# Pool's low-part subtractions issued in two or three parts each

## The chip, the cores and the metric

The kernel runs on one core of a Trainium2 chip. The metric is the device time of one execution in microseconds, from a handful of runs; beside it stands one profiled execution, from which all rows below come. The engines are named as the profile names them: PE is the matrix engine, ACT the scalar engine, DVE the vector engine, Pool (POOL) the GpSimd engine, SP the queue that issues most DMAs.

## The reference

The reference is one transformer layer on 32 batches of 56 tokens of 128 channels, all in fp32: cross attention to a context of 1500 rows, then a mixture of eight experts with a shared one. Cut to what matters here:

```python
x = x + xattn(layernorm(x), ctx, Wq, Wk, Wv, Wo, bo)     # 16 heads of 64, context 1500 x 128
# sim = q @ k.T * scale; attn = softmax(sim); out = attn @ v; out @ Wo.T + bo
h = layernorm(x)
shared = silu(h @ sg.T) * (h @ su.T) @ sd.T
probs = softmax(h @ gate_w.T); topw, topi = top_k(probs, 2); topw = topw / topw.sum()
x = x + shared + sum_over_experts(topw * ffn_e(h))        # 8 experts, hidden width 352
```

## The kernel before

The weights of the queries and keys are multiplied once (G), so the scores of a batch are one product of A (128 channels by 896 rows, 16 heads by 56 tokens) with the transposed context, and likewise Fw joins the value and output weights. To reach fp32 accuracy from PE's faster format, each operand is kept as a rounded high part and a low part, low = value minus high, and each product is three matmuls: high by high, high by low, low by high.

The attention runs over pairs of batches, `PAIRS` = 16. A pair has `STEPS` = 14 steps, seven tiles of 128 score rows for each of its two batches (u = 0 and 1); n is the step in the pair, i = n % 7 the tile in its batch. Every engine has its own program of steps, laid out by `turns`, and they meet in semaphores alone; within an engine everything runs in the order written.

In a step PE turns the last tile's probabilities (12 transposes in three banks, line 665), makes three score blocks of 128x500 with three matmuls each (627 to 629), and adds a few chunks of the value product (648 to 650); in some steps it also projects the next pair's A (680) and makes the output product (692). DVE takes the maxima of the scores (1101, 1105), subtracts to make `pT_lo`, the low part of the turned probabilities, in three blocks (1078), and makes the reciprocals of the row sums (1088, 1090). ACT makes the exponentials (929) and `pT_hi` (943). Pool scales the probabilities in three thirds of 500 columns (553) and splits the next operands into parts.

Pool's splits stand ahead of the scaling in its step: at i = 0 `ctxT_hi`, at i = 1 `ctxT_lo`, at i = 2 `A_hi` and `A_lo` (all for the next batch), at i = 3 `ctx_hi` and at i = 4 `ctx_lo` (for this batch). High parts are written by `round_hi` (404), low parts by `rest_lo` (407), a subtraction with two inputs in SBUF. `ctxT` and `ctx` arrive in the same buffer, `raw`; SP loads the next one when `raw_free` says that the last low part is done. PE waits for `ctxT_split` and `A_split` at the first tile of a batch, and for `ctx_split` at chunk 0 of the value product, where it is placed by `PV_AT`: at i = 4 or later, chunk 0 comes at i = 5 and so needs `ctx_lo` of i = 4.

Beside its main work DVE runs short chains for the rows that are through attention, cut into places 0 to 3 of each step (`beside`). In steps 8 to 13 `normalise_row` handles the pair before, and Pool joins it at n = 10 with `deviation` (464, 466). In steps 0 to 7 `route` handles the pair before that one: it picks the two best experts of 112 rows, on tiles of 8 columns. Three of its instructions have two SBUF inputs: `best` (1186) at n = 1, place 2, `rest` (1196) at n = 2, place 2, and `best` again (1203) at n = 3, place 1. Place 2 lies between DVE's subtractions for bank 1 and bank 2 of `pT_lo`, and PE may overwrite a bank of turned probabilities only when its `pT_lo` is done (`lo_done`).

Of the kernel before, what the change touches and what calls it, by code (L numbers as in the profile page):

```python
# [18 lines left out]
B, NQ, D, M = 32, 56, 128, 1500  # L19
SCALE = DH ** -0.5  # L20
EPS = 1e-5
ROWS = HEADS * NQ
TILES = ROWS // P
KP, KC = 125, 12
QUADS, CQ = 3, 4
THIRD = M // 3
# [43 lines left out]
def build_kernel(nc, x_tok, ctx, ctxT, wq, wk, wv, woT, bo, gate_wT, guT, dT, out):  # L70
    with ExitStack() as st:
        def sb(stack, name, shape, dt=F32):
            return stack.enter_context(nc.sbuf_tensor(name, shape, dt))
# [4 lines left out]
        def sem(name):  # L78
            return st.enter_context(nc.semaphore(name))
# [29 lines left out]
        ctxT_hi, ctxT_lo, ctx_hi, ctx_lo, A_hi, A_lo = ([None, None] for _ in range(6))  # L109


        with ExitStack() as early:
# [5 lines left out]
            raw = sb(early, "raw", [P, KC * D])  # L118
# [80 lines left out]
        ctxT_split, ctx_split, A_split = sem("ctxT_split"), sem("ctx_split"), sem("A_split")  # L199
# [47 lines left out]
        def first(k):  # L247
            return isinstance(k, int) and k == 0
# [4 lines left out]
        def no_next(k):  # L253
            return isinstance(k, int) and k >= PAIRS - 1
# [10 lines left out]
        def after_two(k):  # L265
            return not (isinstance(k, int) and k < 2)
# [129 lines left out]
        def _(pool):  # L396
            def held(sem, value):

                if not isinstance(value, int) or value > 0:
                    pool.wait_ge(sem, value)  # L400
                    pool.sem_inc(pool_held, 1)

            def round_hi(out, in_):
                nc.gpsimd.tensor_scalar(out, in_, 1.0, 1.0, ALU.mult, ALU.mult).then_inc(pool_hi, 1)

            def rest_lo(out, in_, hi):
                return nc.gpsimd.tensor_tensor(out, in_, hi.bitcast(F32), ALU.subtract)  # L407


            def split_T_hi(b, u, loads):  # L410
                pool.wait_ge(raw_loaded, 16 * loads)
                held(s_ready, 3 * TILES * (b - 1))
                round_hi(ctxT_hi[u][:], raw[:, 0:M])

            def split_T_lo(u, his):
                pool.wait_ge(pool_hi, his)
                rest_lo(ctxT_lo[u][:], raw[:, 0:M], ctxT_hi[u][:]).then_inc(ctxT_split, 1)

            def split_A(k, u, his):
                pool.wait_ge(A_copied, AEV * k + AEV)  # L420
                held(s_ready, 3 * TILES * (2 * k + u - 1))
                src = A_raw[:, u, :, :].rearrange("p h q -> p (h q)")
                round_hi(A_hi[u][:], src)
                pool.wait_ge(pool_hi, his)
                rest_lo(A_lo[u][:], src, A_hi[u][:]).then_inc(A_split, 1)

            nc.gpsimd.memset(eps[:], EPS).then_inc(eps_ready, 1)
            nc.gpsimd.memset(ident[:], 0.0).then_inc(ident_zero, 1)
# [20 lines left out]
            for j in range(AEV):  # L449
                pool.wait_ge(A_copied, j + 1)  # L450
                heads = slice(j * HPE, j * HPE + HPE)
                rows = slice(j * HPE * NQ, (j + 1) * HPE * NQ)
# [3 lines left out]
            def residual(q):  # L456
                pool.wait_ge(res_loaded, 16 * q + 16)
                pool.wait_ge(loaded_rows, 32)
                nc.gpsimd.tensor_tensor(x_res[:], x_res[:], bo_rows[:], ALU.add).then_inc(res_ready, 1)

            def deviation(q):
                held(r_var_ready, q + 1)
                for n in range(NEWTON):
                    nc.gpsimd.tensor_scalar(r_term[:], r_rstd[:], r_rstd[:, 0:1], r_half[:, 0:1], ALU.mult, ALU.mult).then_inc(r_term_made, 1)
                    held(r_term_made, NEWTON * q + n + 1)
                    nc.gpsimd.tensor_scalar(r_rstd[:], r_term[:], 1.5, r_rstd[:, 0:1], ALU.add, ALU.mult).then_inc(r_rstd_ready, 1)
                    held(r_rstd_ready, NEWTON * q + n + 1)

            def second_row(q):

                if isinstance(q, int) and q == 0:
                    pool.wait_ge(tables_ready, 6)
                held(x2_ready, q + 1)
                nc.gpsimd.tensor_copy(xw[:, 1, 0:D], xw[:, 0, 0:D]).then_inc(ids_copied, 1)
                nc.gpsimd.tensor_copy(xw[:, :, IDCOL:IDCOL + 1].bitcast(I32), ids[:, :, bass.ds(q, 1)]).then_inc(ids_copied, 1)

            def keep(q):
                held(x2T_copied, q + 1)
                nc.gpsimd.tensor_copy(xnT[:, slot(q)], x2T[:]).then_inc(x2T_kept, 1)

            def scatter(q):
                pool.wait_ge(xs_cleared, 32 * (TQ + 1))
                pool.wait_ge(ids_copied, 2 * q + 2)
                pool.wait_ge(weights_ready, q + 1)
                held(slots_ready, q + 1)
                for c in range(2):
                    pool.indirect_dma_start(out=xs_dram, out_offset=bass.IndirectOffsetOnAxis(ap=slot_at[:, c:c + 1], axis=0),
                                            in_=xw[:, c, :], in_offset=None).then_inc(xs_sent, 16)
# [12 lines left out]
            def x2_round(n, r):  # L501
                nc.gpsimd.tensor_scalar(x2_hi[:, r], xnT[:, r], 1.0, 1.0, ALU.mult, ALU.mult).then_inc(x2_rounded, 1)

            def x2_rest(n, r):
                pool.wait_ge(x2_rounded, n + 1)
                nc.gpsimd.tensor_tensor(x2_lo[:, r], xnT[:, r], x2_hi[:, r].bitcast(F32), ALU.subtract).then_inc(x2_split, 1)

            def step(k, n):
                u, i = n // TILES, n % TILES
                b, nu = 2 * k + u, 1 - u  # L510
                if n == 8 and after_two(k):
                    scatter(k - 2)
                if n == 5 and not first(k):
                    residual(k - 1)
                if n == 12 and not first(k):
                    second_row(k - 1)
                if n == 13 and not first(k):
                    keep(k - 1)
                if no_next(k) and n == STEPS - 2:
                    pool.wait_ge(A_made, AEV * PAIRS)  # L520
                    pool.wait_ge(x2T_kept, PAIRS - 2)
                    x2_round(0, slice(0, (PAIRS - 2) * PT))
                if no_next(k) and n == STEPS - 1:
                    x2_rest(0, slice(0, (PAIRS - 2) * PT))
                last_batch = no_next(k) and u == 1
                his = 3 * b + 1 if not last_batch else 3 * b - 1
                loads = 2 * b + 1 if not last_batch else 2 * b
                if not last_batch:
                    if i == 0:
                        split_T_hi(b + 1, nu, loads + 1)  # L530
                    if i == 1:
                        split_T_lo(nu, his + 1)
                        pool.wait_ge(ctxT_split, b + 2)
                        pool.sem_inc(raw_free, 1)
                    if i == 2:
                        split_A(k + u, nu, his + 2)
                if i == 3:
                    pool.wait_ge(raw_loaded, 16 * (loads + 2))
                    held(pv_done, 2 * b - 2)
                    round_hi(ctx_hi[u][:], raw[0:KP, :].rearrange("p (c d) -> p c d", c=KC))  # L540
                if i == 4:
                    pool.wait_ge(pool_hi, his + 3)
                    rest_lo(ctx_lo[u][:], raw[0:KP, :].rearrange("p (c d) -> p c d", c=KC), ctx_hi[u][:]).then_inc(ctx_split, 1)
                    pool.wait_ge(ctx_split, b + 1)
                    pool.sem_inc(raw_free, 1)
                if n == 10 and not first(k):
                    deviation(k - 1)
                g = k * STEPS + n
                held(rec_done, g + 1)
                pr = probs[n % 2]  # L550
                for t in range(3):
                    c = slice(t * THIRD, t * THIRD + THIRD)
                    nc.gpsimd.tensor_scalar(pr[:, c], pr[:, c], rec_sum[:, n % 2:n % 2 + 1], 1.0, ALU.mult, ALU.mult).then_inc(norm_done, 1)  # L553
# [49 lines left out]
            for r in range(SL):  # L603
# [3 lines left out]
                    in_=y_sb[r % YB][:], in_offset=None).then_inc(y_sent[r % YB], 16)  # L607
# [418 lines left out]
        def _(dve):  # L1026
# [54 lines left out]
            def sums(k, n):  # L1081

                exists, g, _, _ = tile_of(k, n, 1)
                if not exists:
                    return
                u = (n - 1) % 2
                dve.wait_ge(exp_done, 3 * g + 3)
                nc.vector.tensor_reduce(row_sum, part_sum[:, u, :], AX.X, ALU.add).then_inc(sum_done, 1)
                dve.wait_ge(sum_done, g + 1)
                nc.vector.reciprocal(rec_sum[:, u:u + 1], row_sum).then_inc(rec_done, 1)  # L1090
# [283 lines left out]
```

## Time and profile before

| what | value |
|---|---|
| runs | 1578.96, 1584.84, 1584.31 us; median 1584.31 us |
| the profiled execution, its own time | 1580.35 us |
| its span, first to last instruction | 1578.5 us |
| mean granted clock of PE | 0.977 |
| busy: PE, DVE, Pool, ACT | 95%, 76%, 63%, 61% |

The span is 1.85 us less than the time of the same execution. PE is busy nearly all the time, so the time is what PE does, what it waits for, and how fast its clock is; the other engines matter where PE waits for them. A busy PE is not PE at its peak: the ends of matmuls are modelled, so starts are the firmer reading.

### The profile page before, as it was taken

To read this page: it belongs to the slowest core of one execution; us is meant where nothing else is said; L and a number is where in the kernel's file an instruction comes from. 1 tells how busy PE (TensorE), PEld (TensorE's weight loads), DVE (VectorE), ACT (ScalarE), POOL (GpSimd) and SP (SyncE) were. 2 spreads that over 40 slices of the span, in tenths; PEclk is the share of its full clock that TensorE was granted. 3 is DMA by queue.
4 is the path that set the end of the run, shared out by engine and by line. 5 is a ranking of instruction groups with operands and counts; after the bars stand their busy time and mean duration, and the time that the engine had idled before them with its cause. 6 is when DMAs were issued, how large, how long until landed. Compare 5 with 4: busy or idle time off the path is not lost.

```text
span 1578.5 us, 31318 instructions
## 1 busy us (share of the span) xinstructions
PE 1505.5 (95%) x8962; PEld 1352.4 (86%) x8962; DVE 1194.5 (76%) x2800; ACT 955.3 (61%) x2397; POOL 998.9 (63%) x1140
## 2 busy tenths in 40 slices
PE   8999999999999999999999999999999999997897
PEld 6889888888989888888989888888989898887797
DVE  6786877878786877878787877878787877874777
ACT  3766666655665656655665656566656666655474
POOL 4676667676666757676666757676665657667342
PEclk9999999999999999999999999999999999998899
DMA  8555111101110111101110111100110101112123
GB/s 160 81 102 85 55 40 46 39 25 39 45 39 22 42 39 45 39 25 39 45 39 22 42 39 45 39 28 37 45 39 28 39 37 45 40 64 98 28 66 101
DMA packets 67377, 77.78 MB, mean 49 GB/s; under 512 B 19392, under 2 KB 57008, under 8 KB 67328
## 3 DMA queue, kind: packets, MB, share of 16 engines
q1 hardware_dynamic: 65184, 73.01, 16.9%
q0 software_dynamic: 2144, 4.16, 0.8%
q8 instruction: 25, 0.41, 0.1%
q14 instruction: 24, 0.20, 0.1%
HBM read 63.24 MB, written 13.91 MB: 49 GB/s over the span
## 4 chain that ended last, share of the span: by engine, by line
PE 74%; DVE 9%; POOL 8%; issue 6%; ACT 1%; DMA 1%; POOLq 0%; DVEq 0%; SPq 0%; ACTq 0%
PE turned L665 14%; PE S L627 8%; PE Ups L648 8%; PE S L629 8%; PE S L628 7%; PE Ups L650 7%; PE Ups L649 7%; PE misc L680 3%; PE misc L692 3%; POOL ctx_lo L407 3%; POOL probs L553 3%; DVE r_best L1186 3%; DVE pT_lo L1078 2%; DVE small L1101 2%; PE Ups L823 2%
## 5 line engine op out<-in xcount | busy, mean ns | idle before, releaser
L929 ACT ACTIVATE probs<-S,small 128x500 f32<-128x500 f32 x672 | 450.1, 674 | 469.0 <-DVE small L1105 469.0
L553 POOL TENSOR_SCALAR probs<-probs,small 128x500 f32<-128x500 f32 x672 | 447.8, 683 | 447.8 <-DVE small L1090 434.6
L1078 DVE TENSOR_TENSOR pT_lo<-turned,pT_hi 125x512 fp32r<-125x512 f32 x672 | 452.0, 684 | 180.3 <-ACT pT_hi L943 179.1
L1101 DVE TENSOR_REDUCE small<-S 128x1 f32<-128x500 f32 x672 | 451.2, 677 | 121.0 <-PE S L629 118.1
L943 ACT ACTIVATE pT_hi<-turned 125x512 fp32r<-125x512 f32 x672 | 378.6, 601 | 67.6 <-PE turned L665 64.7
L665 PEld LDWEIGHTS turned<-ident,probs 128*125 128x125 f32 x2688 | 329.5, 187 | 51.4 <-issue 38.7
L665 PE MATMUL turned<-ident,probs 128*125 128x128 f32 x2688 | 339.0, 274 | 34.8 <-DVE pT_lo L1078 34.8
L648 PE MATMUL Ups<-pT_hi,ctx_hi 125*128 125x512 f32 (+1 forms) x768 | 285.8, 372 | 8.1 <-POOL ctx_lo L407 4.1
L627 PE MATMUL S<-ctxT_hi,A_hi 128*128 128x500 f32 x672 | 287.1, 427 | 1.7 <-POOL A_lo L407 1.7
L650 PE MATMUL Ups<-pT_hi,ctx_lo 125*128 125x512 f32 (+1 forms) x768 | 281.3, 366 | 0.0
L649 PE MATMUL Ups<-pT_lo,ctx_hi 125*128 125x512 f32 (+1 forms) x768 | 280.3, 365 | 0.0
L629 PE MATMUL S<-ctxT_hi,A_lo 128*128 128x500 f32 x672 | 268.5, 399 | 0.0
L628 PE MATMUL S<-ctxT_lo,A_hi 128*128 128x500 f32 x672 | 266.8, 397 | 0.0
L648 PEld LDWEIGHTS Ups<-pT_hi,ctx_hi 125*128 125x128 f32 x768 | 146.4, 191 | 34.2 <-issue 14.5
L649 PEld LDWEIGHTS Ups<-pT_lo,ctx_hi 125*128 125x128 f32 x768 | 147.0, 191 | 19.5
L650 PEld LDWEIGHTS Ups<-pT_hi,ctx_lo 125*128 125x128 f32 x768 | 145.5, 189 | 17.3
L629 PEld LDWEIGHTS S<-ctxT_hi,A_lo 128*128 128x128 f32 x672 | 130.3, 194 | 27.0
L627 PEld LDWEIGHTS S<-ctxT_hi,A_hi 128*128 128x128 f32 x672 | 130.3, 194 | 20.4 <-issue 1.9
L628 PEld LDWEIGHTS S<-ctxT_lo,A_hi 128*128 128x128 f32 x672 | 130.9, 195 | 17.8
L929 ACT ACTIVATION_READ_ACCUMULATOR probs<-S,small 128x1 f32 x672 | 133.3, 198 | 0.0
L407 POOL TENSOR_TENSOR ctx_lo<-raw,ctx_hi 125x1536 fp32r<-125x1536 f32 x32 | 111.5, 3486 | 0.0
L407 POOL TENSOR_TENSOR ctxT_lo<-raw,ctxT_hi 128x1500 fp32r<-128x1500 f32 x32 | 108.9, 3403 | 0.4
(192 smaller groups left out, 1564.4 us busy)
## 6 DMA issues: line engine op xcount, KB each, us to landing
raw<-ctxT SPq DMA_DIRECT2D x32, 750.0 KB
raw<-ctx SPq DMA_DIRECT2D x32, 750.0 KB
x_by_rank<-template SPq DMA_DIRECT2D x14, 516.0 KB, 9.5
gu_raw<-guT SPq DMA_DIRECT2D x9, 352.0 KB, 4.8
xs<-x_by_rank SPq DMA_DIRECT2D x35, 65.0 KB, 1.9
d_raw<-dT SPq DMA_DIRECT2D x9, 192.0 KB, 4.8
y_back<-y_by_choice SPq DMA_DIRECT2D x4, 256.0 KB, 3.9
x_res<-x_tok SPq DMA_DIRECT2D x16, 56.0 KB, 7.4
```

The lines of the kernel that those rows point to most:

```text
L553: nc.gpsimd.tensor_scalar(pr[:, c], pr[:, c], rec_sum[:, n % 2:n % 2 + 1], 1.0, ALU.mult, ALU.mult).then_inc(norm_done, 1)
L627: nc.tensor.matmul(out, A_hi[u][:, r], ctxT_hi[u][:, c], start=True, stop=False)
L628: nc.tensor.matmul(out, A_hi[u][:, r], ctxT_lo[u][:, c], start=False, stop=False)
L629: nc.tensor.matmul(out, A_lo[u][:, r], ctxT_hi[u][:, c], start=False, stop=True).then_inc(s_ready, 1)
L648: nc.tensor.matmul(out, ctx_hi[u][:, c, :], pT_hi[half][:, c, :], start=(c == 0), stop=False)
L649: nc.tensor.matmul(out, ctx_hi[u][:, c, :], pT_lo[half][:, c, :], start=False, stop=False)
L650: mm = nc.tensor.matmul(out, ctx_lo[u][:, c, :], pT_hi[half][:, c, :], start=False, stop=(c == KC - 1))
L665: mm = nc.tensor.transpose(turned[q][0:KP, j, :], probs[(n - 1) % 2][:, c:c + KP], ident[:])
L929: nc.scalar.activation(probs[n % 2][:, t * THIRD:t * THIRD + THIRD], S[:, t, 0:THIRD], ACT.Exp, bias=neg_max[:, n % 2:n % 2 + 1], accum_ou ...
L943: nc.scalar.activation(pT_hi[half][:, q * CQ:q * CQ + CQ, place * P:place * P + P], turned[q][0:KP, :, :], ACT.Copy).then_inc(hi_done, 1)
L1078: nc.vector.tensor_tensor(pT_lo[half][:, c, r], turned[q][0:KP, :, :], pT_hi[half][:, c, r].bitcast(F32), ALU.subtract).then_inc(lo_done, 1)
L1101: nc.vector.tensor_reduce(part_max[:, t:t + 1], S[:, t, 0:THIRD], AX.X, ALU.max).then_inc(pmax_done, 1)
```

## The change

`rest_lo` is called for parts of its operands, one after the other, with the semaphore on the last part alone. `ctxT_lo` (128x1500) is made in three parts of 500 columns, `A_lo` (128x896) in two of 448, `ctx_lo` (125x1536) in three of 512. Who waits for what, the order of the steps and all other work stay as they are; the first batch's `A_lo`, already in four parts, stays too.

```diff
+            def rest_parts(out, in_, hi, parts):
+                for p in parts:
+                    ins = rest_lo(out(p), in_(p), hi(p))
+                return ins
...
             def split_T_lo(u, his):
                 pool.wait_ge(pool_hi, his)
-                rest_lo(ctxT_lo[u][:], raw[:, 0:M], ctxT_hi[u][:]).then_inc(ctxT_split, 1)
+                thirds = [slice(t * THIRD, t * THIRD + THIRD) for t in range(3)]
+                rest_parts(lambda c: ctxT_lo[u][:, c], lambda c: raw[:, c], lambda c: ctxT_hi[u][:, c], thirds).then_inc(ctxT_split, 1)
...
-                rest_lo(A_lo[u][:], src, A_hi[u][:]).then_inc(A_split, 1)
+                halves = [slice(0, ROWS // 2), slice(ROWS // 2, ROWS)]
+                rest_parts(lambda c: A_lo[u][:, c], lambda c: src[:, c], lambda c: A_hi[u][:, c], halves).then_inc(A_split, 1)
...
-                    rest_lo(ctx_lo[u][:], raw[0:KP, :].rearrange("p (c d) -> p c d", c=KC), ctx_hi[u][:]).then_inc(ctx_split, 1)
+                    rows = raw[0:KP, :].rearrange("p (c d) -> p c d", c=KC)
+                    quads = [slice(c * CQ, c * CQ + CQ) for c in range(QUADS)]
+                    rest_parts(lambda c: ctx_lo[u][:, c, :], lambda c: rows[:, c, :], lambda c: ctx_hi[u][:, c, :], quads).then_inc(ctx_split, 1)
```

## Rows read from the trace of the kernel before

**Rows 1.** The page, part 1: busy us, share of the span, instructions.
```profile
PE 1505.5 (95%) x8962; PEld 1352.4 (86%) x8962; DVE 1194.5 (76%) x2800; ACT 955.3 (61%) x2397; POOL 998.9 (63%) x1140
```

**Rows 2.** Who waited for whom, whole span: total us, times, longest us.
```profile
PE turned L665 <- DVE pT_lo L1078: 34.8, 29, 2.1
...
POOL ctx_hi L404 <- DMA raw<-ctx: 4.4, 4, 1.5
...
PE Ups L648 <- POOL ctx_lo L407: 4.1, 13, 0.5
```

**Rows 3.** Timeline of PE, steps 1 and 2: start, length, idle before in brackets.
```profile
639.35 1.04 PE L665 MATMUL turned<-ident,probs 128*125 128x128 f32 x8
642.54 0.67 PE L665 MATMUL turned<-ident,probs 128*125 128x128 f32 x4 [2.15 <-DVE pT_lo L1078]
...
650.06 0.67 PE L665 MATMUL turned<-ident,probs 128*125 128x128 f32 x4 [0.26 <-DVE pT_lo L1078]
```

**Rows 4.** Timeline of DVE in the same steps.
```profile
638.89 2.91 DVE L1186 SCALAR_TENSOR_TENSOR r_best<-r_prob,tops,prefer 112x8 f32<-112x8 f32 x1
...
648.04 1.27 DVE L1196 SCALAR_TENSOR_TENSOR r_rest<-sel,r_prob 112x8 f32<-112x8 f32 x1
```

**Rows 5.** Timeline of Pool, steps 11 of one pair, 1 and 2 of the next.
```profile
617.04 3.49 POOL L407 TENSOR_TENSOR ctx_lo<-raw,ctx_hi 125x1536 fp32r<-125x1536 f32 x1
620.96 2.00 POOL L553 TENSOR_SCALAR probs<-probs,small 128x500 f32<-128x500 f32 x3 [0.43 <-POOL ctx_lo L407]
...
638.38 3.39 POOL L407 TENSOR_TENSOR ctxT_lo<-raw,ctxT_hi 128x1500 fp32r<-128x1500 f32 x1
644.19 2.00 POOL L553 TENSOR_SCALAR probs<-probs,small 128x500 f32<-128x500 f32 x3 [2.42 <-DVE small L1090]
...
647.17 2.11 POOL L407 TENSOR_TENSOR A_lo<-A_raw,A_hi 128x896 fp32r<-128x896 f32 x1
```

**Rows 6.** Line 1186 over the whole span: shortest, median, longest ns.
```profile
L1186 DVE SCALAR_TENSOR_TENSOR r_best<-r_prob,tops,prefer x16: 370/2885/2931, 196.8 to 1460.5; 112x8 f32<-112x8 f32 x16
```

**Rows 7.** Busy time by stretch: us, busy by engine, granted clock, DMA share, GB/s.
```profile
643.50:646.92 3.42, 3.42 (x10) 2.81 (x9) 2.21 (x7) 0.35 (x1) 2.73 (x4) 0.50 0.29 111
```

**Rows 8.** The same view, from one line 1186 to the next.
```profile
196.75:284.13 87.38, 84.56 (x508) 75.77 (x507) 66.90 (x159) 54.21 (x138) 58.38 (x67) 1.00 0.11 39
284.13:372.79 88.66, 85.98 (x508) 76.95 (x507) 68.49 (x160) 54.22 (x138) 58.26 (x67) 0.98 0.11 37
...
1082.10:1168.65 86.55, 84.17 (x508) 75.70 (x507) 67.00 (x159) 54.32 (x138) 58.21 (x67) 1.00 0.11 38
...
1257.27:1345.98 88.71, 85.94 (x508) 77.00 (x507) 68.28 (x159) 54.03 (x138) 58.20 (x67) 0.98 0.11 37
```

**Rows 9.** Pool's groups by shape: count, busy us, mean ns, idle before.
```profile
L407 POOL TENSOR_TENSOR ctx_lo<-raw,ctx_hi 125x1536 fp32r<-125x1536 f32 x32 | 111.5, 3486 | 0.0
L407 POOL TENSOR_TENSOR ctxT_lo<-raw,ctxT_hi 128x1500 fp32r<-128x1500 f32 x32 | 108.9, 3403 | 0.4
L407 POOL TENSOR_TENSOR A_lo<-A_raw,A_hi 128x896 fp32r<-128x896 f32 x31 | 65.4, 2109 | 2.6
...
L407 POOL TENSOR_TENSOR A_lo<-A_raw,A_hi 128x224 fp32r<-128x224 f32 x4 | 2.6, 660 | 0.5 <-ACT A_raw L872 0.3 <-POOL ctxT_lo L407 0.2
```

**Rows 10.** Timelines of Pool and DVE: Pool instructions back to back, DVE between.
```profile
208.19 1.34 POOL L553 TENSOR_SCALAR probs<-probs,small 128x500 f32<-128x500 f32 x2
...
208.50 0.38 DVE L1203 SCALAR_TENSOR_TENSOR r_best<-r_rest,tops,prefer 112x8 f32<-112x8 f32 x1
...
1460.20 1.72 POOL L493 TENSOR_TENSOR gu_lo<-gu_raw,gu_hi 128x704 fp32r<-128x704 f32 x1
1461.87 1.00 POOL L498 TENSOR_TENSOR d_both<-d_raw,d_both 128x384 fp32r<-128x384 f32 x1
...
1460.54 1.39 DVE L1186 SCALAR_TENSOR_TENSOR r_best<-r_prob,tops,prefer 112x8 f32<-112x8 f32 x1
```

**Rows 11.** Timeline of PE in step 11, at chunk 0 of the values.
```profile
620.68 0.49 PE L648 MATMUL Ups<-pT_hi,ctx_hi 125*128 125x512 f32 x1 [0.41 <-POOL ctx_lo L407]
```

## The prediction

> **What bounds the kernel now.** The page's busy table comes first: PE is busy 95% of the span [rows 1], so only what PE waits for, and its clock, can be worth much. Next come the waits of PE. One is large: the transposes of line 665 waited 34.8 us in 29 cases for `pT_lo`, made by DVE [rows 2]. The other that touches this change is small: 4.1 us in 13 cases for `ctx_lo`, made by Pool.
>
> The timeline of PE shows where the first lies. In step 1 the last four transposes start at 642.54, 2.15 us after PE ran dry; in step 2 they wait another 0.26 us [rows 3]. Going to DVE's timeline at that place, the reader sees what held `pT_lo`: line 1186, an operation on 8 columns, lies ahead of it and lasts from 638.89 to 641.80; in step 2 line 1196 lasts 1.27 us [rows 4]. That is no time for 8 columns, so DVE was kept waiting inside the instruction. Pool's timeline says by what: `ctxT_lo` ran from 638.38 to 641.77, and line 1186 ended 0.03 us later; `A_lo` ran from 647.17 to 649.28, and line 1196 ended at 649.31 [rows 5]. When nothing long runs on Pool, line 1186 takes 370 ns; its median over 16 is 2885 [rows 6], and 14 of the 16 are of that long kind.
>
> The stall costs more than itself. From 643.50 to 646.92, right after PE's 2.15 us of idling, its granted clock is 0.50 [rows 7], the lower of its two levels. The stretches from one line 1186 to the next, a pair of batches each, show the price: 88.7 us with a clock of 0.98, and 86.55 and 87.38 us in two pairs where the clock stayed at 1.00 although the stall was there [rows 8]. Of the 14 long stalls, 12 are followed by such a drop (the first and the last whole such pair stand there).
>
> **The change part by part.** *Price of a cut.* `A_lo` takes 2109 ns at 896 columns and 660 at 224 [rows 9]: 2.16 ns a column and 177 ns fixed. The same line gives 3411 ns at 1500, where 3403 was measured. So a part of 500 columns takes 177 + 500 x 2.15 = 1.25 us, one of 448 takes 1.14 us and one of 512 takes 1.28 us. Each extra instruction costs Pool 0.15 to 0.18 us (the lower end if it overlaps its forerunner by some 0.03 us, as Pool's instructions in a row do: the second of [rows 10] starts at 1461.87, before 1460.20 + 1.72). In all 32 x 2 + 31 + 32 x 2 = 159 more instructions, 24 to 29 us more of Pool's time, nearly all of it in gaps where Pool waits for DVE.
>
> *What comes sooner.* Line 1186 starts 0.51 us after `ctxT_lo` [rows 4, 5]. If DVE gets in at the end of the first part, it waits 1.25 - 0.51 = 0.74 us and lasts 0.76 instead of 2.89: 2.12 us sooner. `pT_lo` and the transposes behind it follow directly, so PE's gap of 2.15 shrinks to about 0.03. That is 14 x 2.12 = 29.7 us.
>
> Whether DVE gets in between two Pool instructions decides this. Line 1203 at 208.50 started while the first of two back-to-back scalings (208.19 to 209.53) ran and ended at 208.88, in the middle of the two. Line 1186 at 1460.54 ended at 1461.93, at the end of one Pool subtraction, and the next had started at 1461.87 [rows 10]. So it does get in, also between two subtractions, and Pool's next was not visibly longer.
>
> *The clock.* If the gap goes, nothing is left there that lowered the clock: the 0.26 us of step 2 and the 0.41 us of step 11 are followed by no drop. A pair would fall from 88.65 towards 86.55, 2.1 us, in 12 pairs. But in the pair of 86.55 the second wait, in step 2, had gone as well, because line 1196 met `A_hi` rather than `A_lo`. After the change it may meet `A_hi`, or the first or second half of `A_lo`, where it waits at most 1.14 us. Bounds: 1.7 us a pair if that wait stays (half of the 3.4 us at half clock), 2.1 if it goes. I take 1.9, in the middle, since after the change both engines come earlier in step 2 and which comes first is within 0.3 us: 12 x 1.9 = 22.8 us.
>
> *What comes later.* In step 11 Pool is late already: `ctx_lo` ends at 620.53 and PE starts chunk 0 at 620.68 after 0.41 us of idling [rows 5, 11]. Two more instructions put 0.30 to 0.36 us straight onto PE: with some 15 such pairs 4.5 to 5.4 us, taken as 5. The other splits have cover. Step 1: `ctxT_lo` ended at 641.77 and Pool's next scaling began at 644.19, since DVE's reciprocal was late [rows 5]. With DVE 2.1 us sooner, that reciprocal comes about when the longer `ctxT_lo` ends (642.1); the scaling may then start some 0.4 us after the end, as it did behind `ctx_lo` (0.43). PE turns those tiles only after nine score matmuls and twelve of the values, some 4 us of work, and 0.7 us of scaling serve its first bank, so over 1 us of cover is left; without it each 0.3 us would cost 14 x 0.3 = 4 us. `A_lo` and `ctxT_lo` are wanted several steps later, and `raw` comes free 0.3 us later for a load that held Pool up in 4 cases in the whole run [rows 2]. These three are set at nothing, bounds -1 to +4 us together.
>
> *Sum*, against the profiled execution: 1580.35 - 29.7 - 22.8 + 5 = 1532.9 us. That execution stands 0.25% below the median of the three runs (1584.31), and what separates runs may be how many pairs drop the clock, so I leave the sum as the forecast of the median: **1533 us**, own range 1524 to 1545.
>
> **The rivals.** *DVE doesn't get in* (the change doesn't do what it says, and the kernel gets slower). If Pool's next part always takes the port before DVE's waiting instruction, line 1186 waits for all three parts: 14 x 0.33 = 4.6 us more, line 1196 adds 12 x 0.15 = 1.8, step 11 adds 5, and nothing is gained: 1592 us. It decides at one point, the first part's end. For it: Pool's instructions overlap by some 0.03 us, so there is no empty moment between them. Against it: both cases of [rows 10]. Chance 0.06. The Trainium skill bears on this rival: in "GPSIMD Engine Reference", section 2.1, it says that consecutive Pool instructions are no barrier, each of Pool's cores going on to the next as soon as its own share is done, and in "SBUF — State Buffer", section "Who interferes with whom", that whichever engine issues first holds the shared port for its whole instruction. Taken together they would let a Pool that runs on without pause keep DVE out, the 1592 us; [rows 10] speak against that reading.
>
> *The clock still drops.* If what lowers it is not the gap but the thin stretch of transposes around it, the 22.8 us shrink to the second wait alone, some 2: 1554 us. For it: two of 14 stalls brought no drop, so the gap alone doesn't decide. Against it: the same transposes stand in every step, with no drop elsewhere. Chance 0.09.
>
> *The drop moves to step 11.* PE's gap there grows to about 0.75 us; if that brings a drop in each of 15 pairs at 1.7 us, 25 us are given back: 1558 us. The trace has no gap between 0.6 and 2.1 us in these pairs to tell. Chance 0.06.
>
> *Another engine takes over.* DVE has 67 to 68 us of work in a pair and Pool 58 [rows 8]; a new pair of about 85 us leaves both room, but steps 1 to 3 hold DVE's long chains, and half of the gain could stop there: 1557 us. Chance 0.05.
>
> **How the numbers follow.** Forecast 0.74, DVE kept out 0.06, clock still drops 0.09, drop moves 0.06, another engine 0.05. The range runs from 1523, the lower end of the terms, to 1558, which takes in the three partial cases; outside are the kept-out case and the forecast's tails. A measurement of this kernel tells about 0.5% (8 us) from no change. Faster by more than that is every case but the first: 0.94 less 0.01 for mishaps, 0.93; within 0.5%: 0.03; slower: 0.04, most of the 1592 us.
>
> **What would show it.** Right: line 1186 at about 0.76 us; PE's wait for `pT_lo` at line 665 down from 34.8 to under 8 us; the stretch from one line 1186 to the next near 85 us with clock 1.00; the mean clock up from 0.977 towards 0.99; `ctxT_lo` in parts of 1.25 us; PE's wait for `ctx_lo` up from 4.1 to about 9 us. Wrong: line 1186 at 2.9 us or more (DVE kept out); pairs with clock 0.98 and a short line 1186 (the clock had another cause); or a gap of PE of over 0.5 us at a new place in steps 1 to 3 (another engine).

## The result, and the profile after

| what | before | after |
|---|---|---|
| median of the runs, us | 1583.99 (four runs) | 1538.04 (four runs, 1536.96 to 1539.27) |
| the profiled execution, its own time | 1580.35 | 1537.88 |
| its span | 1578.5 | 1535.9 |
| mean granted clock of PE | 0.977 | 0.990 |

After over before is 0.9717, with a 95% interval of 0.9695 to 0.9738: the kernel after is 2.8% faster, 45.95 us by the medians and 42.5 by the two profiled executions. The forecast was 1533, its range 1523 to 1558. In the kernel after, every line behind the new helper has moved down: 1186 is now 1196, 1196 is 1206, 1210 is 1220, 665 is 675, 627 to 629 are 637 to 639, 648 is 658, 553 is 563, and 1078 is 1088.

The page of the kernel after, part 1, as in [rows 1]: Pool has 159 instructions more and 23.0 us more busy time, so a cut costs it 0.145 us.

```profile
PE 1487.3 (97%) x8962; PEld 1336.8 (87%) x8962; DVE 1163.2 (76%) x2800; ACT 953.7 (62%) x2397; POOL 1021.9 (67%) x1299
```

The waits of the kernel after, as in [rows 2] (total us, times, longest): the large wait has gone, and the two small ones have grown.

```profile
PE turned L675 <- DVE pT_lo L1088: 1.4, 2, 1.2
...
POOL ctx_hi L404 <- DMA raw<-ctx: 23.7, 29, 1.6
...
PE Ups L658 <- POOL ctx_lo L407: 11.3, 15, 0.8
```

The line of `best` over the whole span of the kernel after, as in [rows 6] (shortest, median, longest ns), and then `rest` likewise:

```profile
L1196 DVE SCALAR_TENSOR_TENSOR r_best<-r_prob,tops,prefer x16: 347/776/1372, 195.9 to 1416.2; 112x8 f32<-112x8 f32 x16
```
```profile
L1206 DVE SCALAR_TENSOR_TENSOR r_rest<-sel,r_prob x16: 168/775/783, 201.6 to 1419.4; 112x8 f32<-112x8 f32 x16
```

The timelines of the kernel after in steps 1 and 2 of one pair: Pool, then DVE, then PE, each from its own answer.

```profile
622.23 3.70 POOL L407 TENSOR_TENSOR ctxT_lo<-raw,ctxT_hi 128x500 fp32r<-128x500 f32 x3
626.29 2.00 POOL L563 TENSOR_SCALAR probs<-probs,small 128x500 f32<-128x500 f32 x3 [0.36 <-POOL ctxT_lo L407]
628.26 0.94 POOL L404 TENSOR_SCALAR A_hi<-A_raw 128x896 fp32r<-128x896 f32 x1
629.28 2.24 POOL L407 TENSOR_TENSOR A_lo<-A_raw,A_hi 128x448 fp32r<-128x448 f32 x2
```
```profile
622.74 0.77 DVE L1196 SCALAR_TENSOR_TENSOR r_best<-r_prob,tops,prefer 112x8 f32<-112x8 f32 x1
...
628.43 0.78 DVE L1206 SCALAR_TENSOR_TENSOR r_rest<-sel,r_prob 112x8 f32<-112x8 f32 x1
```
```profile
623.21 1.72 PE L675 MATMUL turned<-ident,probs 128*125 128x128 f32 x12
```

`best` starts 0.51 us after Pool's three parts of `ctxT_lo`, as in [rows 4, 5], and ends at 623.51: 1.28 us into Pool's 3.70, which is just behind the end of the first part (1.25 us by the prediction). PE's twelve transposes follow each other without the 2.15 us of [rows 3]. `rest` starts inside `A_hi` and ends at 629.21, as `A_hi` does.

From one line 1196 to the next in the kernel after, as in [rows 8], and then the loop from 200 to 1368 us as one stretch (us, busy by engine, granted clock, DMA share, GB/s): these two pairs take 85.22 and 85.55 us, and the loop runs at full clock throughout.

```profile
537.52:622.74 85.22, 84.38 (x508) 75.78 (x507) 65.95 (x159) 54.09 (x138) 59.64 (x77) 1.00 0.11 39
622.74:708.29 85.55, 84.69 (x508) 75.94 (x507) 66.32 (x160) 54.10 (x138) 59.66 (x77) 1.00 0.11 39
200.00:1368.00 1168.00, 1156.76 (x6944) 1038.82 (x6943) 904.61 (x2169) 740.13 (x1876) 812.41 (x1038) 1.00 0.11 38
```

**Where the time came from, and where some was lost.** The length of a step is read from its first score matmul to the next step's. Its medians over eleven pairs differ in four of the 14 steps only:

| step | before | after | difference |
|---|---|---|---|
| 1 (the stall) | 7.79 | 5.68 | -2.11 |
| 2 (clock, second wait) | 7.52 | 5.70 | -1.82 |
| 11 and 12 (`ctx_lo`) | 5.55 + 6.16 | 5.61 + 6.71 | +0.61 |
| the pair | 88.64 | 85.32 | -3.32 |

Pool makes `ctx_lo` in its step 11, and chunk 0, which waits for it, stands in PE's step 12: what the prediction calls the gap in step 11 is in the table's step 12. The loss comes together over steps 8 to 12. There the chain of waits of the kernel after runs through a transfer (start us, us, what):

```profile
666.99 3.71 POOL ctxT_lo L407 x3
670.77 8.47 DMA raw<-ctx
...
686.19 3.73 POOL ctx_lo L407 x3
690.06 0.50 PE Ups L658
```

Pool's timeline of the kernel before in these steps, then that of the kernel after, shows what this transfer held up:

```profile
687.10 3.43 POOL L407 TENSOR_TENSOR ctxT_lo<-raw,ctxT_hi 128x1500 fp32r<-128x1500 f32 x1
...
697.03 2.00 POOL L553 TENSOR_SCALAR probs<-probs,small 128x500 f32<-128x500 f32 x3 [0.33 <-DVE small L1090]
699.00 1.47 POOL L404 TENSOR_SCALAR ctx_hi<-raw 125x1536 fp32r<-125x1536 f32 x1
...
705.64 3.50 POOL L407 TENSOR_TENSOR ctx_lo<-raw,ctx_hi 125x1536 fp32r<-125x1536 f32 x1
```
```profile
666.99 3.70 POOL L407 TENSOR_TENSOR ctxT_lo<-raw,ctxT_hi 128x500 fp32r<-128x500 f32 x3
...
679.50 1.48 POOL L404 TENSOR_SCALAR ctx_hi<-raw 125x1536 fp32r<-125x1536 f32 x1 [0.58 <-DMA raw<-ctx]
...
686.15 3.76 POOL L407 TENSOR_TENSOR ctx_lo<-raw,ctx_hi 125x512 fp32r<-125x512 f32 x3
```

Before, `ctx_hi` began as soon as the scaling ahead of it ended and waited for nothing; 11.90 us lie between the starts of `ctxT_lo` and `ctx_hi`. After, `raw` comes free 0.27 us later, so SP issues the load later, and `ctx_hi` waits for it: 12.51 us here, 0.27 of the difference from the later issue and 0.34 from a load that in this pair is used 8.73 us after its issue, where before it was 8.39. Over the pairs the start of `ctx_hi` shifts by a median of 0.34 us. The load had hardly any room before either: the median from its issue to the start of `ctx_hi` is 8.40 us before and 8.44 after. What `ctx_hi` loses, `ctx_lo` loses, and it adds its own two cuts; PE at chunk 0 waits for the sum. The gap of PE there, in this pair:

```profile
690.06 0.50 PE L658 MATMUL Ups<-pT_hi,ctx_hi 125*128 125x512 f32 x1 [0.83 <-POOL ctx_lo L407]
```

### The profile page after: what moved, and what is told of

Its sections match the earlier page's. It is cut to its first block, busy times and chain, and to the rows that moved or that the text cites. A ratio compares the mean times of both kernels' runs of the same rounds, so it can differ in the third digit from the quotient of the medians.

```text
span 1535.9 us, 31477 instructions
## 1 busy us (share of the span) xinstructions
PE 1487.3 (97%) x8962; PEld 1336.8 (87%) x8962; DVE 1163.2 (76%) x2800; ACT 953.7 (62%) x2397; POOL 1021.9 (67%) x1299
## 4 chain that ended last, share of the span: by engine, by line
PE 70%; POOL 14%; issue 5%; DMA 5%; DVE 3%; ACT 1%; SPq 0%; POOLq 0%; DVEq 0%; ACTq 0%
PE turned L675 14%; PE Ups L658 8%; PE Ups L660 8%; PE Ups L659 8%; PE S L637 7%; PE S L639 7%; PE S L638 7%; DMA raw<-ctx 5%; POOL ctx_lo L407 4%; PE misc L690 3%; POOL probs L563 3%; POOL ctxT_lo L407 2%; PE misc L702 2%; PE Ups L833 1%; POOL x_by_rank L495 1%
## 5 line engine op out<-in xcount | busy, mean ns | idle before, releaser
L658 PE MATMUL Ups<-pT_hi,ctx_hi 125*128 125x512 f32 (+1 forms) x768 | 283.8, 370 | 15.1 <-POOL ctx_lo L407 11.3
L637 PE MATMUL S<-ctxT_hi,A_hi 128*128 128x500 f32 x672 | 281.0, 418 | 1.8 <-POOL A_lo L407 1.8
L639 PE MATMUL S<-ctxT_hi,A_lo 128*128 128x500 f32 x672 | 261.7, 389 | 0.0
L638 PE MATMUL S<-ctxT_lo,A_hi 128*128 128x500 f32 x672 | 260.5, 388 | 0.0
L639 PEld LDWEIGHTS S<-ctxT_hi,A_lo 128*128 128x128 f32 x672 | 126.4, 188 | 25.7
L637 PEld LDWEIGHTS S<-ctxT_hi,A_hi 128*128 128x128 f32 x672 | 127.1, 189 | 19.6 <-issue 2.0
L638 PEld LDWEIGHTS S<-ctxT_lo,A_hi 128*128 128x128 f32 x672 | 127.4, 190 | 16.8
L407 POOL TENSOR_TENSOR ctx_lo<-raw,ctx_hi 125x512 fp32r<-125x512 f32 x96 | 120.4, 1284 | 0.0
L407 POOL TENSOR_TENSOR ctxT_lo<-raw,ctxT_hi 128x500 fp32r<-128x500 f32 x96 | 118.3, 1263 | 0.4
```

The source lines that it names most:

```text
L637: nc.tensor.matmul(out, A_hi[u][:, r], ctxT_hi[u][:, c], start=True, stop=False)
L638: nc.tensor.matmul(out, A_hi[u][:, r], ctxT_lo[u][:, c], start=False, stop=False)
L639: nc.tensor.matmul(out, A_lo[u][:, r], ctxT_hi[u][:, c], start=False, stop=True).then_inc(s_ready, 1)
L658: nc.tensor.matmul(out, ctx_hi[u][:, c, :], pT_hi[half][:, c, :], start=(c == 0), stop=False)
```

## The experiments

The theory: an instruction of DVE with two SBUF inputs waits inside itself for the Pool instruction that is running; only `ctxT_lo` of step 1 matters for the gain, through the stall and through the clock; the other cuts bring nothing and cost time in step 11. Rivals: Pool's cuts help in another way, the clock drops for another reason, or the load costs nothing. Diffs are against the kernel after unless said otherwise; each kernel is compared with runs of before made beside it (medians 1581.51, 1582.77 and 1580.87 us in the three groups).

### One cut alone: `ctxT_lo` of step 1

```diff
-                thirds = [slice(t * THIRD, t * THIRD + THIRD) for t in range(3)]
+                parts = [slice(t * THIRD, t * THIRD + THIRD) for t in range(3)] if u == 1 else [slice(0, M)]
...
-                halves = [slice(0, ROWS // 2), slice(ROWS // 2, ROWS)]
+                halves = [slice(0, ROWS)]
...
-                    quads = [slice(c * CQ, c * CQ + CQ) for c in range(QUADS)]
+                    quads = [slice(0, KC)]
```

> Only the ctxT_lo made in step 1 is in three parts; the one of step 8, A_lo and ctx_lo are whole. Theory (the wait of DVE's line 1186 behind this one Pool instruction is the whole gain, and the other splits only cost): line 1186 lasts 0.77 us, clock 1.00 in the pairs, step 11 as in the kernel before, 1529 to 1531 us, faster than the changed kernel by 7 to 9. Rival (shorter Pool instructions help DVE everywhere, each split its share): slower than the changed kernel, 1545 us or more.

Measured: 1528.16 us (1527.55 to 1530.29), 0.9667 of before, interval 0.9651 to 0.9683. The line of `best`, the waits, and one pair of this kernel:

```profile
L1196 DVE SCALAR_TENSOR_TENSOR r_best<-r_prob,tops,prefer x16: 352/775/1370, 195.5 to 1409.2; 112x8 f32<-112x8 f32 x16
```
```profile
POOL ctx_hi L404 <- DMA raw<-ctx: 16.9, 18, 1.5
...
PE Ups L658 <- POOL ctx_lo L407: 4.5, 13, 0.7
```
```profile
621.00:705.80 84.80, 84.45 (x510) 75.84 (x509) 65.92 (x159) 54.22 (x138) 58.59 (x69) 1.00 0.11 39
```

The whole gain comes from cutting one of the six low parts of a pair, and PE's wait for `ctx_lo` is back near the 4.1 us of [rows 2]. (Of the 16.9 us that `ctx_hi` waits here, some 0.9 us a pair stand in step 3, without PE losing anything by it; from the second pair on, the `ctx_hi` of step 10 waits for nothing.) Steps 11 and 12 take 5.55 and 6.22 us, within 0.06 of before. The same kernel again:

> The t_first kernel on the chip of this call, so that moved3 can be read beside it. 1527 to 1531 us; pairs of 84.8 us.

Measured: 1529.81 us (1528.66 to 1530.11), 0.9677, interval 0.9647 to 0.9707. Against the kernel after, 0.9717 (0.9695 to 0.9738), this version is about 0.4 to 0.5% faster again, some 7 us, which is the size of the difference between the two waits for `ctx_lo`, 11.3 - 4.5 = 6.8 us. The two kernels were not run beside each other, nor, where the record names it, on the same chip; the ratios to before stand for that, and a part of the difference may belong to the chips (see the load of `ctx` below). It has the lowest time of all versions.

### All cuts but that of `ctxT_lo`

```diff
-                thirds = [slice(t * THIRD, t * THIRD + THIRD) for t in range(3)]
+                parts = [slice(0, M)]
```

> A_lo in two and ctx_lo in three parts, ctxT_lo whole. Theory: line 1186 stays at 2.9 us and the clock still drops in 12 pairs; PE's wait in step 11 grows by 0.3 us in 15 pairs, so 1586 to 1589 us. Rival (each split its share of the gain): 1575 us or less.

Measured: 1574.03 us (1571.48 to 1576.31), 0.9956, interval 0.9942 to 0.997. The 1586 to 1589 us of the theory missed. The time lies where the rival, each cut its share of the gain, had put it (1575 us or less), so the rows have to tell whether for the rival's reason. The line of `best`, three pairs of this kernel, and PE's wait for `ctx_lo`:

```profile
L1196 DVE SCALAR_TENSOR_TENSOR r_best<-r_prob,tops,prefer x16: 354/2890/2920, 197.7 to 1452.2; 112x8 f32<-112x8 f32 x16
```
```profile
547.90:636.98 89.08, 86.00 (x508) 77.11 (x507) 67.85 (x159) 54.35 (x138) 59.08 (x73) 0.98 0.10 37
636.98:723.85 86.87, 84.18 (x508) 75.71 (x507) 67.00 (x159) 54.39 (x138) 59.08 (x73) 1.00 0.11 38
723.85:810.66 86.81, 84.12 (x508) 75.70 (x507) 67.00 (x159) 54.39 (x138) 59.06 (x73) 1.00 0.11 38
```
```profile
PE Ups L658 <- POOL ctx_lo L407: 8.2, 15, 0.8
```

The stall is whole, 2890 ns and a gap of PE of 2.13 us in every pair, as the theory says. But the clock dropped after it in 5 of the 13 whole pairs, where it did so in 11 of 13 before. Each drop is worth 89.08 - 86.87 = 2.2 us, so six fewer bring 13 us, and the cuts of `ctx_lo` take a part back: the gap in step 11 is 0.55 us, from 0.29, and step 12 lasts 6.46 us, from 6.16, in 15 pairs 4.5 us. So the gain of 7.5 us is one of the clock, not of shorter waits of DVE. All five runs have it, which suggests that the cuts have to do with it; how, and why the same gap brings a drop in some pairs and not in others, stays open, and no run tells it.

### How long a part may be: the first cut at 1000 and at 1250 columns

As the first experiment, with this in place of its first change (1250 for the other):

```diff
+                parts = [slice(0, 1000), slice(1000, M)] if u == 1 else [slice(0, M)]
```

> t_first with the cut of step 1's ctxT_lo at column 1000 (two parts, 1000 and 500). The first part takes 2.33 us, so line 1186 lasts 1.84 us and PE's gap in step 1 is 1.1 us in 14 pairs, 15 us over t_first. Theory (the clock falls with the length of the gap): no drop, 1543 us. Rival (any stall at this place lowers the clock): drops in most pairs, up to 1566 us.

> The same with the cut at column 1250. First part 2.86 us, line 1186 2.38 us, gap 1.6 us, 22 us over t_first without drops (1551 us), 1574 us with drops in 12 pairs. It lies between a gap of 1.1 and the 2.15 us of the kernel before, which brought a drop in 12 of 14 pairs there and in 6 of 14 in a_and_ctx; I expect some pairs with drops, 1551 to 1574 us.

Measured, a single time each: 1540.66 and 1550.29 us. For 1000 and then 1250 columns, the line of `best`, PE's wait for `pT_lo` and the loop as one stretch; before's loop, which has the same bounds, stands last:

```profile
L1196 DVE SCALAR_TENSOR_TENSOR r_best<-r_prob,tops,prefer x16: 798/1830/1864, 195.8 to 1419.8; 112x8 f32<-112x8 f32 x16
```
```profile
PE turned L675 <- DVE pT_lo L1088: 17.0, 16, 1.2
```
```profile
200.00:1380.00 1180.00, 1161.14 (x6989) 1044.63 (x6987) 910.58 (x2183) 746.62 (x1886) 802.88 (x927) 1.00 0.12 40
```
```profile
L1196 DVE SCALAR_TENSOR_TENSOR r_best<-r_prob,tops,prefer x16: 356/2374/2408, 197.9 to 1429.4; 112x8 f32<-112x8 f32 x16
```
```profile
PE turned L675 <- DVE pT_lo L1088: 24.9, 16, 1.6
```
```profile
200.00:1380.00 1180.00, 1153.25 (x6949) 1037.92 (x6950) 912.32 (x2174) 743.17 (x1874) 795.70 (x918) 1.00 0.11 38
```
```profile
200.00:1380.00 1180.00, 1144.37 (x6757) 1025.57 (x6758) 912.73 (x2118) 722.31 (x1826) 775.50 (x878) 0.98 0.11 38
```

With 500, 1000, 1250 and 1500 columns in Pool's first part, `best` lasts 0.775, 1.83, 2.37 and 2.89 us: 0.54 us for 250 columns, which is Pool's 2.15 ns a column. Only the last part of `ctxT_lo` carries a semaphore, so no semaphore ends the wait: that shows that DVE waits for the end of the Pool instruction that is running. The 1540.66 us come near the theory's 1543; at 1250 columns drops were expected in some pairs, and none came. The run at 1250 also takes the two terms of the forecast apart. PE's gap is still 1.62 us in 14 pairs, but the clock never drops in the loop. The kernel is 1582.77 - 1550.29 = 32.5 us faster than before; the shorter gap gives (2.13 - 1.62) x 14 = 7.1 of it, and the other 25.4 are the clock with the second wait (`rest` meets only the last 0.27 us of `A_hi` here and takes 282 ns): step 2 lasts 5.44 us instead of 7.52, and 12 x 2.08 = 25.0. So the gap itself, 14 x 2.1, and the drop behind it are two prices of about the same size, and in these two executions gaps of 1.08 and 1.62 us cost the first alone.

### The load of `ctx`: `ctxT_lo` of step 8 cut alone

```diff
+                parts = [slice(t * THIRD, t * THIRD + THIRD) for t in range(3)] if u == 0 else [slice(0, M)]
```

(and `halves` and `quads` as in the first experiment)

> Only the ctxT_lo of step 8 (and the first of all) is in three parts, all else whole. Theory (the load of ctx that follows it is only just hidden before, so 0.3 us later in raw_free reaches ctx_hi, Pool's chain and PE in step 11): ctx_hi waits for its load in most pairs, PE's gap in step 11 grows from 0.29 to about 0.55 us, 1587 to 1589 us. Rival (the load has slack, as the prediction had it): step 11 as before, 1583 to 1585 us.

Measured: 1581.62 us, 1.0001 of before, interval 0.9991 to 1.0011: no cost clear of the noise, where 1587 to 1589 was expected. Step 12 grew by 0.15 us (6.16 to 6.31), not by 0.3. `ctx_hi` starts 8.19 us after the load's issue here, and the load's last packet is done 7.48 us after it, 0.2 us sooner than in the profiled executions of before and after (7.66 and 7.73). With so much less, the later issue costs little. Whether the load is faster for this kernel or was so by chance was the next question, for the kernel after and for this one:

> The changed kernel itself, beside the other three on one chip. In its first profile PE's gap in step 11 was 0.81 us where the working had 0.6, and ctx_hi waited for its load in 29 cases. In t_second, with the same later load, that wait was nearly absent and the load's packets were done 7.5 us after issue, not 7.7 to 7.9. Theory: the load ends so close to its use that its own length decides; with packets done in 7.5 us here, the gap is about 0.65 us and the time 1533 to 1536 us; with 7.8 us, 0.8 us and 1537 to 1539. Rival (the wait is made by the shorter pair, not by the load's length): 0.8 us in either case.

> The t_second kernel once more, for the load of ctx. Where its packets were done 7.5 us after issue, ctx_hi started 8.19 us after it and step 11's gap grew to 0.42 us; where they were done after 7.7 us, ctx_hi started 8.42 us after issue in the other kernels. Theory (the load's own length decides): with 7.7 us here, ctx_hi starts 8.4 us after issue and the gap is 0.6 us; with 7.5 us, 8.2 and 0.4 again. Rival (the pair's length decides): 8.2 and 0.4 in either case.

Measured: the kernel after 1537.23 us (1535.36 to 1539.99), 0.971, interval 0.9688 to 0.9731, with a load of 7.69 us, PE's wait for `ctx_lo` 11.1 us, and its gap in step 11 0.80 us. The kernel with step 8 cut alone took 1576.27 us (a single time), again with a load of 7.49 and `ctx_hi` at 8.20 us, a gap of about 0.4 us. So the kernel after is confirmed. The record names the chip of each of these runs, and the length of the load goes with the chip, not with the kernel: 7.67 to 7.76 us in four executions on chip 7 (among them the kernel after and the runs at 1000 and 1250 columns), 7.42 to 7.53 in seven on chips 13 and 14, whether `ctxT_lo` of step 8 was cut or not. Both runs of this kernel were on chips with the shorter load, so the price of the later load where the load takes 7.7 us is not settled by a kernel of its own. That a later issue costs its 0.27 us there is read from the timelines of the kernel after, and not shown by the one cut alone.

### The other way: DVE's instructions moved, Pool left as before

These are against the kernel before. The first moves the routing chain on by two places or one, seven instructions in all:

```diff
-                if (n, place) == (1, 2):
+                if (n, place) == (2, 0):
...
-                if (n, place) == (1, 3):
+                if (n, place) == (2, 1):
...
-                if (n, place) == (2, 2):
+                if (n, place) == (3, 0):
...
-                if (n, place) == (2, 3):
+                if (n, place) == (3, 1):
```

and the next three, at (3, 1), (3, 2) and (3, 3), each one place on.

> The kernel before, Pool untouched; on DVE the routing chain is moved to later places (line 1186 from step 1 place 2 to step 2 place 0, line 1196 from step 2 place 2 to step 3 place 0, the links between them along). Theory (DVE waits because Pool's ctxT_lo runs at that moment): line 1186 then meets a scaling at most, under 0.8 us, no gap of PE in step 1, clock 1.00, and no cost on Pool: 1524 to 1533 us. Rival (the 2.9 us belong to the instruction or to its place in the chain, not to Pool): line 1186 stays near 2.9 us and the time above 1565 us.

Measured: four runs of 1540.09, 1550.9, 1556.22 and 1565.06 us, where 1524 to 1533 was expected. Worked out without the longest of them the ratio is 0.9778, interval 0.9738 to 0.9818, so whether it is 2% faster stays unclear. `best` of line 1186 falls to 216 ns, and pairs with nothing in the way take 84.3 us. But in others, later links of the chain met Pool's next long instructions. DVE, then Pool, then PE of such a pair, and the clock behind it:

```profile
558.26 1.50 DVE L1203 SCALAR_TENSOR_TENSOR r_best<-r_rest,tops,prefer 112x8 f32<-112x8 f32 x1
...
563.38 3.58 DVE L1210 TENSOR_SCALAR sel<-r_best,r_place 112x8 f32<-112x8 f32 x1
```
```profile
558.28 1.47 POOL L404 TENSOR_SCALAR ctx_hi<-raw 125x1536 fp32r<-125x1536 f32 x1 [0.66 <-DMA raw<-ctx]
561.49 2.00 POOL L553 TENSOR_SCALAR probs<-probs,small 128x500 f32<-128x500 f32 x3 [1.74 <-DVE small L1090]
563.46 3.48 POOL L407 TENSOR_TENSOR ctx_lo<-raw,ctx_hi 125x1536 fp32r<-125x1536 f32 x1
```
```profile
569.15 1.99 PE L665 MATMUL turned<-ident,probs 128*125 128x128 f32 x8 [2.50 <-DVE pT_lo L1078]
```
```profile
569.20:572.60 3.40, 3.40 (x17) 3.40 (x17) 1.50 (x4) 2.78 (x8) 1.00 (x2) 0.50 0.39 159
```

Line 1210 is a `tensor_scalar` on 8 columns, and it too was held for the whole of `ctx_lo`: 3.58 us, ended at 566.96, 0.02 us after Pool. It had begun 0.11 us before the end of Pool's scaling (563.49), and it did not get in there: Pool's next instruction went ahead of it. This happened in five of the 14 pairs, and in each the gap of PE, 2.50 us and now in a later step, came with the drop of the clock. The Trainium skill, "SBUF — State Buffer", section "Who interferes with whom", says that the port which DVE and Pool share is an exclusive lock, held for a whole instruction by whichever engine issued first, and counts DVE's operations with two SBUF inputs among those that contend, and `tensor_scalar` among those that can. On the whole instruction the traces agree: 2.89, 3.58 and 1.50 us for operations on 8 columns, each ended with Pool's instruction. On who came first their starts do not show it: the last two stand 0.08 and 0.02 us ahead of the Pool instruction that held them. Two smaller moves followed:

> As moved, but lines 1203, 1207 and 1210 keep their places (1200 stands ahead of 1203 in step 3 place 1), since in moved lines 1203 and 1210 met ctx_hi and ctx_lo in some pairs and lasted 1.5 and 3.6 us. Theory (only what runs on Pool at the moment counts): no routing instruction over 0.8 us in the loop, pairs of 84.3 us, 1520 to 1524 us, faster than t_first with Pool untouched. Rival (another of them meets a long Pool instruction from its new place): 1535 us or more, and the trace names it.

> The kernel before with only lines 1186 and 1190 moved: 1186 from step 1 place 2 to step 2 place 0, 1190 from step 1 place 3 to step 2 place 1; Pool untouched, later routing places as before. Theory: line 1186 meets a scaling and lasts 0.22 us as in moved; line 1196 starts about 0.5 us later than in t_first and so meets the end of A_hi (0.3 us); step 1 5.4 and step 2 5.45 us, pairs of 84.4 us, 1521 to 1525 us, faster than t_first. Rival (line 1196 slips past A_hi and meets the whole A_lo): line 1196 near 2 us, 1545 us or more.

Measured: with the first four changes of the diff alone 1533.95 us (1531.59 to 1535.87), 0.969, interval 0.9669 to 0.971; with the first two alone 1541.58 us (1536.08 to 1546.2), 0.975, interval 0.9708 to 0.9791. Both expected 1520 to 1525 and missed it. In the one, step 3 lasts 6.96 us, from 6.34, and line 1203, in place, meets the scaling there (whether it alone costs this, no run separates):

```profile
L1203 DVE SCALAR_TENSOR_TENSOR r_best<-r_rest,tops,prefer x16: 227/628/1344, 206.7 to 1417.0; 112x8 f32<-112x8 f32 x16
```

In the other, a `best` that comes a little later meets a third of the scaling, and then `rest` meets `A_lo` and waits for the rest of it. Two pairs of that kernel:

```profile
713.66 0.22 DVE L1186 SCALAR_TENSOR_TENSOR r_best<-r_prob,tops,prefer 112x8 f32<-112x8 f32 x1
...
716.31 0.28 DVE L1196 SCALAR_TENSOR_TENSOR r_rest<-sel,r_prob 112x8 f32<-112x8 f32 x1
```
```profile
798.11 0.66 DVE L1186 SCALAR_TENSOR_TENSOR r_best<-r_prob,tops,prefer 112x8 f32<-112x8 f32 x1
...
801.37 1.80 DVE L1196 SCALAR_TENSOR_TENSOR r_rest<-sel,r_prob 112x8 f32<-112x8 f32 x1
```

So the move gains as much as all the cuts together when it works, but where each small instruction lands is decided by tenths of a microsecond, and one cut of Pool's instruction is no slower than any move that was tried: 0.9667 and 0.9677 of before, against 0.969 for the best move, with intervals that overlap.

## Why the prediction was right, and where it was wrong

**The forecast was 1533 us, and 1538.04 was measured:** inside the range, 0.3% above the forecast. Term by term, from the table of steps:

| term | forecast | measured |
|---|---|---|
| the stall in step 1 | 14 x 2.12 = 29.7 | 14 x 2.11 = 29.5 |
| the clock and the second wait | 12 x 1.9 = 22.8 | 12 x 1.82 = 21.8 |
| `ctx_lo` in step 11 | -5 | 15 x -0.61 = -9.2 |
| sum | 47.5 | 42.1, and 42.5 by the two profiled executions |

**The stall** went as forecast, by the mechanism forecast: `best` from 2.89 to 0.77 us, where 0.76 was named, and PE's wait for `pT_lo` from 34.8 to 1.4 us, where under 8 was named. The run with this cut alone has the whole gain, the run without it keeps 2890 ns, and the length of `best` follows the length of Pool's first part.

**The clock** went as forecast in the mean: no drop in the loop, 0.990. That a shorter gap went without drops is shown by the runs at 1000 and 1250 columns, one execution each; that the gap alone decides is not so, by the run without the cut of `ctxT_lo`. Where the forecast chose the middle between 1.7 and 2.1, the second wait decided: `rest` meets `A_hi` in nearly every pair, 775 ns against 282 when it meets only the end of it, and step 2 keeps 0.26 us (5.70 against 5.44). It meets neither half of `A_lo`, so the cut of `A_lo` does nothing there: with `A_lo` whole, in the first experiment, step 2 takes 5.69 us.

**The step that failed** is the one that set the later `raw` at nothing: "`raw` comes free 0.3 us later for a load that held Pool up in 4 cases in the whole run [rows 2]. These three are set at nothing, bounds -1 to +4 us together." Four waits were read as slack, but the load was ready just when Pool came to it. Its 0.3 us in each pair, some 4 us, is the upper bound named there, and with it the term of step 11 is 9.2 instead of 5; PE's wait for `ctx_lo` is 11.3 us, where about 9 was named. The 0.3 us of `ctx_lo`'s own cuts came as forecast, as the run without the cut of `ctxT_lo` shows (step 12 6.46 us, the wait 8.2 us). That the rest is the load is read from the timelines; the run with step 8 cut alone shows half of it, 0.15 us, on a chip with a shorter load. With 1 us of the clock and 0.2 of the stall that makes 5.4 us, where the profiled execution shows 1537.88 - 1532.9 = 5.0.

**The rivals.** DVE kept out (1592 us) is refuted at this place: `best` ends with the first of three back-to-back parts, and in the 14 pairs of the loop lasts 0.77 to 0.81 us. In the Trainium skill, "GPSIMD Engine Reference", section 2.1, consecutive Pool instructions are said to be no barrier between Pool's cores; the trace shows that DVE gets the port between them all the same, 0.77 us with parts of about 1.25. As a rule the rival is not refuted: line 1210 of the moved kernel, which began only 0.11 us before the end of a Pool instruction, was kept out for the whole of the next. The drop moving to step 11 did not come: the gap there grew to 0.8 us, and the loop's clock is 1.00. A clock that still drops without the gap is refuted by the same row. No other engine took over: PE is 97% busy, and steps 3 to 7 are unchanged to 0.01 us.

## What to carry to other kernels

Where a small DVE instruction shows a median far above its shortest time, look at what Pool ran at its end; if it ends with a long Pool instruction, cut that one, and only that one, so that a part ends some tenths of a microsecond after the DVE instruction begins (0.11 us was too little, 0.36 us enough [rows 10]); and price the drop of the clock behind PE's gap beside the gap itself. Before an edit that makes a buffer free later is set at nothing, measure from the issue of the next load to its first use: a wait that is seldom seen says that the load was in time, not by how much. Moving the small instruction works too, but only if each later link of its chain also has a quiet place.

## What the runs showed of the hardware that was not expected

- The same gap of PE, 2.13 us, was followed by the half clock in 11 of 13 whole pairs of one kernel and in 5 of 13 of another that differs in Pool's cuts alone. Two executions of one kernel, that with step 8 cut alone, had 11 and 8. Gaps of 1.08 and 1.62 us were followed by none in 14 pairs each, and gaps of 2.50 us in the moved kernel came with the half clock in all five. What decides was not found.
- A DVE `tensor_scalar` of one tensor and a column was held for a whole Pool instruction as well, 3.58 us on 8 columns. It had begun 0.11 us before the Pool instruction ahead of that one ended, and was not let in between the two; `best`, which had waited over 0.7 us, always was.
- The load of `ctx` took 7.5 us on two chips and 7.7 on a third, whatever the kernel, and this 0.2 us is the size of the effect that one experiment was to show.
